# Low-rank products of two token groups side by side in TensorE's array, in a causal-attention and gate kernel on one core

## The chip, the cores and the metric

The kernel runs on one core of a Trainium2 chip. The metric is the device time of one execution in microseconds (us).

## The reference

It takes x [2, 1024, 512] and returns x + s * g. With xn = layernorm(x) over the last axis, s is causal attention with 32 heads of 16 and linear position bias, followed by a projection, and g is the SiLU of a dense layer with two low-rank updates. Only the gate is touched here. It sees the 2048 tokens as 8 groups of 256, and every group has its own pair (A, B), chosen by gate [8, 16]; one more pair (rank 32 too) is shared by all.

```
x = layernorm(hidden)                      # [2048, 512], seen as [8, 256, 512]
A_eff = einsum('bn,nri->bri', gate, lora_A)        # [8, 32, 512]
B_eff = einsum('bn,nor->bor', gate, lora_B)        # [8, 512, 32]
delta = (x @ A_eff.T) @ B_eff.T + (x @ lora_A_shared.T) @ lora_B_shared.T
g = silu(x @ kernel + bias + delta)
s = softmax(q k^T / 16 + alibi, causal) v @ w_proj + b_proj
out = hidden + s * g
```

## The kernel before

Nearly all products are made of f16 pieces: a value is split into a high and a low half, and PASSES lists three products of halves for each. xs holds the normalised tokens, transposed and split, for the whole run. Each engine has its own program; semaphores order them. There is no planner: the order of the work is written out by hand for each engine.

Ahead of the attention steps lies a stage in three parts.

lora_prep (L662) makes the effective low-rank matrices: acat (A of the group and shared A, 64 columns for each group), and with L700 the two halves of B_eff, which VectorE copies to beff (L1353). Semaphore s_le counts VectorE's copies: 9 after the shared rows lbsT (L1346), 10 after the last pieces of acat, 11 and 12 after the halves of beff. SyncE waits for 12 and then issues eight copies of beff's rows to bcat (L520), W_proj (L522, 1 MB), and two copies of the shared rows, repeated for four groups each (L524). bcat, in sc[2] and sc[3], has for each group 64 rows: 32 of its own and 32 shared. Behind them in SyncE's queue stand stack(0, 1) and stack(0, 2) (L479, L484), which bring the pieces of q and k to their places.

The first low-rank stage (L876 to L886) has TensorE compute for each of 8 groups 4 x 3 products with 64 output rows and 256 columns. Group 2i goes to columns 0 to 255 of bank ring[i], group 2i + 1 to columns 256 to 511; all are in partitions 0 to 63. ScalarE evicts a bank in one go (L1133) to axT.

The gate loop (L893) goes over 16 tiles of 128 tokens. Each has 12 products of 128x512 (L902), then one f32 product of 64 rows of axT with the group's bcat (L905), which the profile lists as two records (two passes). Between them stand two pairs of attention maxima (L782, with mask products L793), whose banks fillp, three in turn, VectorE reduces (L1367); there are 54 such fills, which end in tile 13. VectorE scales the tile (z_out, L1413, into one of two buffers), ScalarE takes the SiLU (L1144) and stores it to g_d. TensorE has four banks (ring): at tile i it waits until VectorE has done tile i - 4 (s_z). qk_all (L744) stands behind tiles 3 and 7. At tile 12 VectorE also takes the largest value of W_proj (L1205). Behind the loop TensorE computes the first scores (L819) into the banks of the ring, with four tiles of v (L759) in between, and ScalarE the first exponentials (L1169). L843 is the attention's product with v: f32, with four heads in four parts of 32 columns of the array.

Of the kernel before, what the change touches and what calls it, by code (L numbers as in the profile page):

```python
# [11 lines left out]
ACT = mybir.ActivationFunctionType  # L12

P = 128
BATCH, SEQ, HID = 2, 1024, 512
TOK = BATCH * SEQ
HEADS = 32
HD = HID // HEADS
KT = HID // P
# [4 lines left out]
CH = 512  # L24
# [25 lines left out]
PASSES = [(0, 0), (0, 1), (1, 0)]  # L50
# [6 lines left out]
LORAS, RANK, GROUPS = 16, 32, 8  # L57
GTOK = TOK // GROUPS
NR = LORAS * RANK
RC = 2 * RANK  # L60
# [24 lines left out]
QUARTER = CH // 2  # L85

PER_FFN = 4
FIRST_MAXES = [(0, i) for i in range(NM)] + [(1, i) for i in range(HALF_M)]


# [4 lines left out]
NT = TOK // P  # L95
QK_AT = (3, 7)
NEG_AT = -(-NM // PER_FFN)
INVERSE_AT, NORMAL_AT = (CT, 2), (7, 5)
# [41 lines left out]
def rows_of(half, n):  # L140

    return slice(half * HALF, half * HALF + n)
# [27 lines left out]
def attention_and_gate(nc, x, w_qk, w_v, b_qk, b_v, w_proj, b_proj, gate, w_ffn, b_ffn, lora_a, lora_b,  # L170
                       lora_as, lora_bs, ident_d, ident16_d, identb_d, mask_d, maskb_d, alibi_d, pick_d, ones_d, out):
    ctx = ExitStack()
    with ctx:
        def sb(name, shape, dt):
            return ctx.enter_context(nc.sbuf_tensor(name, shape, dt))

        def sem(name):
            return ctx.enter_context(nc.semaphore(name))
# [4 lines left out]
        g_d = nc.dram_tensor("g_d", [TOK, HID], F32, kind="Internal").ap()  # L183

        xs = sb("xs", [P, HALVES, KT, TOK], F16)
        att = sb("att", [P, KT, TOK], F32)
        qks = [sb(f"qks{i}", [P, 2, PAIRS, SEQ], F16) for i in range(STEPS)]
        sc = [sb(f"sc{i}", [P, 2 * PAIRS, SEQ], F16) for i in range(STEPS)]
# [13 lines left out]
        scale = sb("scale", [P, 6], F32)  # L202
# [3 lines left out]
        ratio = sb("ratio", [P, 1], F32)  # L206
# [36 lines left out]
        ring = [stp[0][:, 0, :], stp[0][:, 1, :], stp[1][:, 0, :], stp[1][:, 1, :]]  # L243
# [26 lines left out]
        s_le = sem("s_le")  # L270
        s_bcat = sem("s_bcat")
        s_wf = sem("s_wf")
        s_ax = sem("s_ax")
        s_axe = sem("s_axe")
        s_ff = sem("s_ff")
        s_z = sem("s_z")
        s_g = sem("s_g")
        s_gst = [sem(f"s_gst{i}") for i in range(3)]
# [49 lines left out]
        def f32view(t):  # L328
            return t[:, :, :].rearrange("p a b -> p (a b)").bitcast(F32)
# [11 lines left out]
        acat = att[:, 3, :].bitcast(F16).rearrange("p (a k g r) -> p a k g r", a=HALVES, k=KT, g=GROUPS)  # L341
        wfs = att[:, 1, :].bitcast(F16).rearrange("p (a k o) -> p a k o", a=HALVES, k=KT)
# [7 lines left out]
        axT = att[:, 0, :]  # L350
        va1 = va[1][:, :, :, :].rearrange("p a b c -> p (a b c)")
        gsel = va1[:, 0:KT * GROUPS * RANK]
        beff = va1[:, 1024:1024 + 2 * HID].rearrange("p (a o) -> p a o", a=2)
        bcat = [f32view(t)[0:RC, :].rearrange("p (g o) -> p g o", g=4) for t in (sc[2], sc[3])]
        wf = probs[0]
        las = raw[0][0:RANK, :]
        lbsT = raw[1][0:RANK, :]
# [5 lines left out]
        g_t = [probs[1 + i // 4][:, i % 4, :] for i in range(8)]  # L363
# [44 lines left out]
        def repeated(a, at, n):  # L408

            return bass.AP(tensor=a.tensor, offset=a.offset, ap=[*a.ap[:at], [0, n], *a.ap[at:]])  # L410
# [8 lines left out]
        def _(sp):  # L419
# [95 lines left out]
            sp.wait_ge(s_ones, 2)  # L515
            stack(0, 0)

            sp.wait_ge(s_le, 12)
            for g in range(GROUPS):
                sp.dma_start(bcat[g // 4][0:RANK, g % 4, :], beff[(g % 4) * RANK:(g % 4 + 1) * RANK, g // 4, :])\  # L520
                  .then_inc(s_bcat, 16)
            sp.dma_start(wp, w_proj.rearrange("(k p) o -> p k o", p=P)).then_inc(s_wp, 16)  # L522
            for t in bcat:
                sp.dma_start(t[RANK:RC, :, :], repeated(lbsT, 1, 4)).then_inc(s_bcat, 16)  # L524
            sp.wait_ge(s_ones, 2 * STEPS)
            stack(0, 1)
            stack(0, 2)
# [109 lines left out]
        def _(pe):  # L637
# [237 lines left out]
            pe.wait_ge(s_le, 12)  # L875
            for i in range(4):  # L876

                for j in range(2):
                    g = 2 * i + j
                    for k in range(KT):  # L880
                        for aa, xa in PASSES:
                            m = pe.matmul(ring[i][0:RC, j * GTOK:(j + 1) * GTOK], acat[:, aa, k, g, :],
                                          xs[:, xa, k, g * GTOK:(g + 1) * GTOK],
                                          start=(k == 0 and (aa, xa) == PASSES[0]),
                                          stop=(k == KT - 1 and (aa, xa) == PASSES[-1]))
                m.then_inc(s_ax, 1)  # L886
# [4 lines left out]

            todo = list(FIRST_MAXES)
            for i in range(NT):  # L893
                g = i * P // GTOK
                if i == 0:
                    pe.wait_ge(s_axe, 4)
                if i >= 4:
                    pe.wait_ge(s_z, i - 3)
                for k in range(KT + 1):
                    if k < KT:  # L900
                        for wa, xa in PASSES:
                            m = pe.matmul(ring[i % 4], xs[:, xa, k, i * P:(i + 1) * P], wfs[:, wa, k, :],  # L902
                                          start=(k == 0 and (wa, xa) == PASSES[0]), stop=False)
                    else:
                        m = pe.matmul(ring[i % 4], axT[0:RC, i * P:(i + 1) * P], bcat[g // 4][:, g % 4, :],  # L905
                                      start=False, stop=True)
                    if todo and k < PER_FFN and k % 2:
                        max_pair(0, *todo.pop(0))
                        todo.pop(0)
                m.then_inc(s_ff, 1)  # L910
                if i in QK_AT:
                    qk_all(2, QK_AT.index(i))
                if i == NEG_AT + 1:
                    neg_part(0)
                if i == NT - 2:
                    assert not todo
                    at_all.append(next_bank(scale_banks, s_bound, Tally()))
                    in_row(1, 2)
# [107 lines left out]
        def _(act):  # L1026
# [103 lines left out]
                qk_out(0, 1, c * CH, CH)  # L1130
            for i in range(4):
                act.wait_ge(s_ax, i + 1)
                act.activation(axT[0:RC, i * CH:(i + 1) * CH], ring[i][0:RC, :], ACT.Identity,  # L1133
                               scale=ratio[0:RC, :]).then_inc(s_axe, 1)
            act.sem_inc(s_exp, 2)
            for i in range(NT):
                if i in QK_AT:
                    qk_out(0, 2, QK_AT.index(i) * CH, CH)
                if i == NEG_AT + 1:
                    neg_out(0)  # L1140
                act.wait_ge(s_z, i + 1)
                if i == 8:
                    act.wait_ge(s_gst[0], 16 * 8)
                act.activation(g_t[i % 8], z_t[i % 2][:, :], ACT.Silu).then_inc(s_g, 1)  # L1144

                act.wait_ge(s_g, i + 1)
                act.dma_start(g_d[i * P:(i + 1) * P, :], g_t[i % 8]).then_inc(s_gst[max(0, i // 4 - 1)], 16)

            def empty(trip, u, n, plan):
                what, *at = EMPTY.get(n, ("",))  # L1150
# [39 lines left out]
            for half, p in enumerate((LAST - 1, LAST)):  # L1190
                act.wait_ge(s_am, p + 1)
                t, hi, lo, bias = pieces_at(p)
# [3 lines left out]
        def _(dve):  # L1196
# [64 lines left out]
            for i in range(4):  # L1261
# [6 lines left out]
                for t in range(4):  # L1268
                    m = dve.bn_aggr(meanvar[:, t, :], stats[:, t, :])
# [27 lines left out]
            for block in range(P // RANK):  # L1297
                rows = slice(block * RANK, (block + 1) * RANK)
                m = dve.tensor_copy(gatep[rows, :].rearrange("p (k g) -> p k g", g=GROUPS),
                                    gateall[rows, :].rearrange("p (g k b) -> p k g b", k=KT, b=P // RANK)[:, :, :, block])  # L1300
# [47 lines left out]
            for k in range(KT):  # L1348
                shared = acat[:, :, k, :, RANK:RC]
                m = pieces_of(shared[:, 0], shared[:, 1], repeated(b[:, k * RANK:(k + 1) * RANK], 1, GROUPS), shared[:, 0])  # L1350
# [55 lines left out]
            dve.wait_ge(s_fixed, 2)  # L1406
            todo = list(FIRST_MAXES)

            def z_out(i):
                dve.wait_ge(s_ff, i + 1)  # L1410
                if i >= 2:
                    dve.wait_ge(s_g, i - 1)
                dve.scalar_tensor_tensor(out=z_t[i % 2][:, :], in0=ring[i % 4], scalar=back[:, 2:3], in1=bfb[:, :],  # L1413
                                         op0=ALU.mult, op1=ALU.add).then_inc(s_z, 1)

            for i in range(NT):
                for j in range(PER_FFN):
                    if todo:
                        max_part(0, todo.pop(0)[1])
                    if len(todo) == len(FIRST_MAXES) - NM and not negs.n:  # L1420
                        for link in range(LINKS):
                            neg_part(0, link)
                    if j == 1 and i:
                        z_out(i - 1)
                    if j == 1 and i == WP_AT:
                        dve.wait_ge(s_wp, 16)
                        largest_to(0, wp.rearrange("p k o -> p (k o)"))
                        dve.sem_inc(s_col, 1)
                    if j == 1 and i == NT - 1:
                        over_row(1, 2)  # L1430
                if i == 0:

                    dve.wait_ge(s_bcat, 16 * (GROUPS + 2))
                    dve.memset(va[1][:, :, :, :].rearrange("p t h (d e) -> p (t h d) e", e=2)[:, :, 1], 1.0)
            z_out(NT - 1)
            dve.wait_ge(s_row, 2 * 2 + 2)
            dve.tensor_copy(bound[:, 5:6], at_all[2][:, P:P + 1]).then_inc(s_bound, 1)
# [258 lines left out]
```

## Time and profile before

| | us |
|---|---|
| median of 3 runs | 715.84 (713.47 to 717.29) |
| profiled execution, time | 713.83 |
| profiled execution, span | 711.8 |
| TensorE busy | 647.1 (91%) |
| VectorE busy | 524.7 (74%) |
| ScalarE busy | 436.3 (61%) |
| GpSimd busy | 177.7 (25%) |

Busy times are of one profiled execution. They are shares over the whole span; the stage that is changed lies between about 57 and 176 us of it, ahead of 16 attention steps that take up the rest. PE is TensorE, PEld its weight loads, DVE VectorE, ACT ScalarE, SPq SyncE's issue of transfers. In the trace stp is the tensor behind the four banks of the ring, att holds axT and acat, sc holds bcat, va holds beff, raw holds the shared rows at first and the scaled tiles later.

### The profile page before, as it was taken

What the parts mean: (1) busy time and instruction counts of PE and PEld (TensorE: products, weight loads), DVE (VectorE), ACT (ScalarE), POOL (GpSimd) and SP (SyncE); (2) the same over time, 40 slices, a digit from 0 to 9 for tenths busy, and PEclk for the clock granted to TensorE, in tenths of its full rate; (3) what the DMA queues carried; (4) which work ended last, traced back from release to release, by engine and by line L of the source; (5) the groups of instructions that cost most, each with busy time, mean ns of one, the idle gap of its engine ahead of it and who ended that gap; (6) DMA issues with size and microseconds to landing.
All of it is one profiled execution on the core that took longest, in us unless ns stands there. A gap on an engine that the chain in (4) does not pass through costs nothing.

```text
span 711.8 us, 17605 instructions
## 1 busy us (share of the span) xinstructions
PE 647.1 (91%) x7385; PEld 325.2 (46%) x7385; DVE 524.7 (74%) x895; ACT 436.3 (61%) x582; POOL 177.7 (25%) x148
## 2 busy tenths in 40 slices
PE   2479989999989999999999999999999998899994
PEld 1257723334444545545454555545454452433341
DVE  6887046673887888788878878887887888765546
ACT  4683111114868777787878778787867777655720
POOL 3577000000262132014203201420330054026000
PEclk9999989999999999999999999999999999999998
DMA  8931331131020221113021111202141122047034
GB/s 318 280 99 47 103 76 46 71 110 60 10 85 12 72 63 41 41 53 92 10 73 50 48 47 45 90 19 74 46 168 38 39 81 76 12 100 245 10 100 178
DMA packets 48710, 57.43 MB, mean 81 GB/s; under 512 B 19632, under 2 KB 26040, under 8 KB 48376
## 3 DMA queue, kind: packets, MB, share of 16 engines
q1 hardware_dynamic: 46328, 52.12, 23.3%
q10 hardware_dynamic: 2304, 4.20, 1.6%
q8 instruction: 59, 0.97, 0.6%
q14 instruction: 19, 0.16, 0.1%
HBM read 29.09 MB, written 9.11 MB: 54 GB/s over the span
## 4 chain that ended last, share of the span: by engine, by line
PE 73%; DVE 13%; DMA 4%; issue 3%; SPq 2%; POOL 2%; ACT 2%; ACTq 0%; DVEq 0%
PE accp L843 17%; PE fillp L744 12%; PE fillp L782 10%; PE stp L819 9%; DVE tops L1367 8%; PE stp L902 6%; PE fillp L759 6%; PE fillp L946 3%; PE stp L827 2%; PE fillp L793 2%; PE stp L905 2%; POOL qks L1546 1%; DMA sc<-inv_d 1%; DMA sc<-raw 1%; SPq L479 1%
## 5 line engine op out<-in xcount | busy, mean ns | idle before, releaser
L1367 DVE TENSOR_REDUCE tops<-fillp 128x4 f32<-128x512 f32 x576 | 371.3, 686 | 125.0 <-PE fillp L782 86.7
L1169 ACT ACTIVATE probs<-stp,exp_scale 128x1024 f32<-128x1024 f32 (+3 forms) x384 | 329.9, 897 | 78.8 <-PE stp L827 60.2
L843 PE MATMUL accp<-probs,va 128*32 128x512 f32 (+3 forms) x1536 | 164.5, 500 | 3.2 <-DVE raw L1403 3.2
L819 PE MATMUL stp<-qks 53*128 53x512 f16 (+3 forms) x768 | 128.4, 330 | 3.5 <-ACT probs L1169 3.4
L782 PE MATMUL fillp<-qks 51*128 51x512 f16 (+3 forms) x832 | 120.0, 315 | 11.2 <-DVE tops L1367 10.7
L744 PE MATMUL fillp<-xs,wqks 128*128 128x256 f16 (+1 forms) x696 | 95.6, 288 | 5.3 <-POOL wqks L1554 5.3
L819 PEld LDWEIGHTS stp<-qks 53*128 53x128 f16 x768 | 37.8, 93 | 97.9 <-issue 60.6
L782 PEld LDWEIGHTS fillp<-qks 51*128 51x128 f16 x832 | 42.5, 93 | 78.1 <-DVE tops L1367 65.9
L744 PEld LDWEIGHTS fillp<-xs,wqks 128*128 128x128 f16 x696 | 64.0, 98 | 30.1 <-issue 12.2
L1535 POOL CAST pieces<-qk 128x512 f16<-128x512 f32 x32 | 19.6, 611 | 210.0 <-ACT qk L1073 210.0
L827 PE MATMUL stp<-maskb,identb 64*128 64x64 bf16 (+1 forms) x1024 | 63.9, 202 | 0.0
L793 PE MATMUL fillp<-identb,maskb 64*128 64x64 bf16 x1024 | 56.4, 189 | 0.0
L827 PEld LDWEIGHTS stp<-maskb,identb 64*128 64x128 bf16 x1024 | 48.8, 95 | 15.6
L1073 ACT ACTIVATE qk<-fillp,bqk,qk_back 128x256 f32<-128x256 f32 (+1 forms) x58 | 34.0, 586 | 35.5 <-PE fillp L744 22.3
L902 PE MATMUL stp<-att,xs 128*128 128x512 f16 x192 | 49.1, 396 | 4.2 <-DMA sc<-raw 4.2
L759 PE MATMUL fillp<-wvs,xs 128*128 128x128 f16 x768 | 48.1, 219 | 3.3 <-DVE tops L1367 3.3
L793 PEld LDWEIGHTS fillp<-identb,maskb 64*128 64x128 bf16 x1024 | 45.6, 95 | 10.6 <-issue 0.3
L1144 ACT ACTIVATE probs<-raw 128x512 f32<-128x512 f32 x16 | 10.1, 629 | 64.7 <-DVE raw L1413 64.7
L843 PEld LDWEIGHTS accp<-probs,va 128*32 128x32 f32 x1536 | 30.4, 108 | 42.3 <-issue 27.7
L759 PEld LDWEIGHTS fillp<-wvs,xs 128*128 128x128 f16 x768 | 43.1, 98 | 6.5 <-DVE tops L1367 5.2
L1554 POOL TENSOR_TENSOR wqks<-wqk,wqks 128x512 f16<-128x512 f32 x8 | 9.5, 1183 | 114.8 <-ACT wqks L1045 114.8
L1538 POOL TENSOR_TENSOR pieces<-qk,pieces 128x512 f16<-128x512 f32 x32 | 37.0, 1157 | 2.6
(147 smaller groups left out, 537.2 us busy)
## 6 DMA issues: line engine op xcount, KB each, us to landing
qks<-pieces SPq DMA_DIRECT2D x192, 64.0 KB
g_d<-probs ACTq DMA_DIRECT2D x16, 256.0 KB, 2.0
att<-raw SPq DMA_DIRECT2D x32, 128.0 KB
sc<-inv_d SPq DMA_DIRECT2D x7, 512.0 KB
probs<-in_L_attn_hidden_states SPq DMA_DIRECT2D x2, 1024.0 KB, 11.3
att<-w_qk SPq DMA_DIRECT2D x1, 2048.0 KB, 12.1
wqk<-w_qk SPq DMA_DIRECT2D x8, 256.0 KB, 3.0
xs<-g_d SPq DMA_DIRECT2D x2, 1024.0 KB, 8.9
```

Source lines behind the costliest of these rows:

```text
L744: m = pe.matmul(bank[:, 0:n], wqks[g][:, wa, k, :], xs[:, xa, k, b * SEQ + lo:b * SEQ + lo + n], start=(k == 0 and (wa, xa) == PASSES[0]), ...
L759: m = pe.matmul(bank[:, t * P:(t + 1) * P], xs[:, xa, k, (b * QT + tt + t) * P:(b * QT + tt + t + 1) * P], wvs[:, wa, k, :], start=(k == 0 ...
L782: m = pe.matmul(to[half][:, at:at + w], q_of(u, half, ROWS_MAX, pair, t * P, (t + 1) * P), k_of(u, half, ROWS_MAX, pair, first * P, first ...
L793: m = pe.matmul(to[half][:, lo:lo + HALF], maskb[rows, e, :], identb[rows, e, e * HALF:(e + 1) * HALF], start=False, stop=(e == 1))
L819: m = pe.matmul(stp[pairs.n % 2][:, j, 0:w], k_of(u, j, ROWS_ALL, pair, kb * P, (kb + 1) * P), q_of(u, j, ROWS_ALL, pair, (c + 1) * CH - w ...
L827: m = pe.matmul(stp[pairs.n % 2][:, j, 0:own], identb[rows, e, :], maskb[rows, e, 0:own], start=False, stop=(e == 1))
L843: m = pe.matmul(accp[VC * h:VC * (h + 1), CH - w:CH], va[b][:, kb, g * HG + h, :], probs[(exps.n // 2 - 1) % 3][:, h, 0:w], start=(kb == 0 ...
L902: m = pe.matmul(ring[i % 4], xs[:, xa, k, i * P:(i + 1) * P], wfs[:, wa, k, :], start=(k == 0 and (wa, xa) == PASSES[0]), stop=False)
L1073: act.activation(qk[:, lo:lo + n], bank[:, 0:n], ACT.Identity, bias=bqk[g][:, 0:1], scale=qk_back[:, 0:1])\
L1169: act.activation(buf[:, 2 * pair:2 * pair + 2, 0:w], stp[i % 2][:, :, 0:w], ACT.Exp, scale=exp_scale[:, 0:1]).then_inc(s_exp, 1)
L1367: dve.tensor_reduce(tops[:, at:at + CT], bank[:, :].rearrange("p (s n) -> p s n", n=P), AX.X, ALU.max)\
L1538: pool.tensor_tensor(pieces[:, 1, part], qk[:, part], pieces[:, 0, part], ALU.subtract).then_inc(s_lo, 1)
```

## The change

Three things are changed together.

1. In the first low-rank stage the products of groups 2i and 2i + 1 alternate. The even group writes partitions 0 to 63 and the odd one 64 to 127 of the same 256 columns of bank i. axT so has 128 partitions and half as many columns, and an eviction is 128x256 instead of 64x512.
2. bcat has the even groups in rows 0 to 63 and the odd ones in rows 64 to 127, all in sc[2]. The gate tiles go in the order 0, 2, 1, 3, 4, 6, 5, 7, ..., so that a pair of tiles has an even and an odd group. The second-stage products of both come behind the second tile's dense products, one in the array's upper and one in its lower 64 rows. VectorE's z_out runs two tiles behind instead of one.
3. SyncE issues the shared rows first (after count 9), then four copies for each half of beff (after 11 and 12), then W_proj.

```diff
+GATE_ORDER = [4 * i + t for i in range(TOK // P // 4) for t in (0, 2, 1, 3)]
...
-        bcat = [f32view(t)[0:RC, :].rearrange("p (g o) -> p g o", g=4) for t in (sc[2], sc[3])]
+        bcat = f32view(sc[2]).rearrange("p (g o) -> p g o", g=GROUPS // 2)
...
-            sp.wait_ge(s_le, 12)
-            for g in range(GROUPS):
-                sp.dma_start(bcat[g // 4][0:RANK, g % 4, :], beff[(g % 4) * RANK:(g % 4 + 1) * RANK, g // 4, :])\
-                  .then_inc(s_bcat, 16)
+            sp.wait_ge(s_le, 9)
+            for j in range(2):
+                sp.dma_start(bcat[j * RC + RANK:(j + 1) * RC, :, :], repeated(lbsT, 1, GROUPS // 2)).then_inc(s_bcat, 16)
+            for half in range(2):
+                sp.wait_ge(s_le, 11 + half)
+                for r in range(4):
+                    g = 4 * half + r
+                    lo = g % 2 * RC
+                    sp.dma_start(bcat[lo:lo + RANK, g // 2, :], beff[r * RANK:(r + 1) * RANK, half, :]).then_inc(s_bcat, 16)
             sp.dma_start(wp, w_proj.rearrange("(k p) o -> p k o", p=P)).then_inc(s_wp, 16)
-            for t in bcat:
-                sp.dma_start(t[RANK:RC, :, :], repeated(lbsT, 1, 4)).then_inc(s_bcat, 16)
...
-                for j in range(2):
-                    g = 2 * i + j
-                    for k in range(KT):
-                        for aa, xa in PASSES:
-                            m = pe.matmul(ring[i][0:RC, j * GTOK:(j + 1) * GTOK], acat[:, aa, k, g, :],
+                for k in range(KT):
+                    for aa, xa in PASSES:
+                        for j in range(2):
+                            g = 2 * i + j
+                            m = pe.matmul(ring[i][j * RC:(j + 1) * RC, 0:GTOK], acat[:, aa, k, g, :],
...
-                for k in range(KT + 1):
-                    if k < KT:
-                        for wa, xa in PASSES:
-                            m = pe.matmul(ring[i % 4], xs[:, xa, k, i * P:(i + 1) * P], wfs[:, wa, k, :],
-                                          start=(k == 0 and (wa, xa) == PASSES[0]), stop=False)
-                    else:
-                        m = pe.matmul(ring[i % 4], axT[0:RC, i * P:(i + 1) * P], bcat[g // 4][:, g % 4, :],
-                                      start=False, stop=True)
-                    if todo and k < PER_FFN and k % 2:
+                for k in range(KT):
+                    for wa, xa in PASSES:
+                        pe.matmul(ring[i % 4], xs[:, xa, k, tile * P:(tile + 1) * P], wfs[:, wa, k, :],
+                                  start=(k == 0 and (wa, xa) == PASSES[0]), stop=False)
+                    if todo and k % 2:
...
-                m.then_inc(s_ff, 1)
+                if i % 2:
+                    for n in (i - 1, i):
+                        g, at = GATE_ORDER[n] // 2, GATE_ORDER[n] % 2 * P
+                        rows = rows_of(g % 2, RC)
+                        pe.matmul(ring[n % 4], axT[rows, g // 2 * GTOK + at:g // 2 * GTOK + at + P], bcat[rows, g // 2, :],
+                                  start=False, stop=True).then_inc(s_ff, 1)
...
-                act.activation(axT[0:RC, i * CH:(i + 1) * CH], ring[i][0:RC, :], ACT.Identity,
-                               scale=ratio[0:RC, :]).then_inc(s_axe, 1)
+                act.activation(axT[:, i * GTOK:(i + 1) * GTOK], ring[i][:, 0:GTOK], ACT.Identity,
+                               scale=ratio[:, :]).then_inc(s_axe, 1)
...
-                    if j == 1 and i:
-                        z_out(i - 1)
+                    if j == 1 and i >= 2:
+                        z_out(i - 2)
...
+            z_out(NT - 2)
             z_out(NT - 1)
```

## Rows read from the trace of the kernel before

**Rows 1.** The page: TensorE's busy time, and the chain that ended last by engine.

```profile
PE 647.1 (91%) x7385; PEld 325.2 (46%) x7385; DVE 524.7 (74%) x895; ACT 436.3 (61%) x582; POOL 177.7 (25%) x148
...
PE 73%; DVE 13%; DMA 4%; issue 3%; SPq 2%; POOL 2%; ACT 2%; ACTq 0%; DVEq 0%
```

**Rows 2.** The chain in order of time (start, length, what), 77 to 106 us.

```profile
77.51 0.58 SPq L520
...
83.90 8.27 DMA sc<-raw
...
92.41 2.72 PE stp L902 x6
...
95.67 2.67 PE stp L902 x6
...
99.72 1.40 PE stp L902 x6
...
103.23 0.86 PE stp L905 x2
104.09 1.40 PE stp L902 x6
```

**Rows 3.** Windows: length, busy PE, PEld, DVE, ACT, POOL, clock, DMA share, GB/s.

```profile
77.50:88.20 10.70, 10.66 (x96) 10.40 (x96) 0.00 (x0) 2.05 (x3) 0.00 (x0) 1.00 0.55 145
88.20:92.40 4.20, 0.00 (x1) 0.02 (x1) 0.00 (x0) 1.97 (x2) 0.00 (x0) 0.88 1.09 234
92.40:98.60 6.20, 6.19 (x25) 1.79 (x27) 1.29 (x2) 0.00 (x0) 0.00 (x0) 0.53 0.31 63
```

**Rows 4.** Line L882: durations in ns (least, median, most), first and last start.

```profile
L882 PEld LDWEIGHTS stp<-xs,att x96: 106/110/110, 77.5 to 87.8; 128*64 128x64 f16 x96
L882 PE MATMUL stp<-xs,att x96: 272/273/297, 77.5 to 87.9; 128*64 128x256 f16 x96
```

**Rows 5.** TensorE's timeline at products that share the array, and L905.

```profile
101.06 0.39 PE L782 MATMUL fillp<-qks 51*128 51x512 f16 x2
...
103.07 1.02 PE L905 MATMUL stp<-sc,att 64*128 64x512 f32 x2
104.03 1.47 PE L902 MATMUL stp<-att,xs 128*128 128x512 f16 x6
...
187.95 1.06 PE L843 MATMUL accp<-probs,va 128*32 128x512 f32 x8
```

**Rows 6.** ScalarE's evictions by line: durations in ns (least, median, most).

```profile
L1133 ACT ACTIVATE att<-stp,ratio x4: 683/683/683, 80.4 to 88.2; 64x512 f32<-64x512 f32 x4
...
L1073 ACT ACTIVATE qk<-fillp,bqk,qk_back x58: 547/565/780, 38.2 to 571.6; 128x256 f32<-128x256 f32 x52, 128x512 f32<-128x512 f32 x6
```

**Rows 7.** Timelines of VectorE and of SyncE's queue, 64 to 73 us.

```profile
67.26 0.67 DVE L1346 COPY raw<-stp 32x512 f32<-32x512 f32 x1
...
71.49 0.68 DVE L1353 COPY va<-stp 128x512 f32<-128x512 f32 x1
...
64.49 0.78 SPq L484 DMA_DIRECT2D qks<-alibi_d  x2
```

**Rows 8.** Transfers issued from 55 to 100 us: count, KB, us to landing.

```profile
sc<-va SPq DMA_DIRECT2D x8, 64.0 KB, 2.0
sc<-raw SPq DMA_DIRECT2D x2, 256.0 KB, 7.9
```

**Rows 9.** VectorE's timeline at tile 12.

```profile
155.78 1.29 DVE L1367 TENSOR_REDUCE tops<-fillp 128x4 f32<-128x512 f32 x2 [1.37 <-PE fillp L782]
...
157.64 2.28 DVE L1205 TENSOR_REDUCE largest<-sc 128x1 f32<-128x2048 f32 x1
```

**Rows 10.** Timelines of TensorE and ScalarE, tile 13 to the first scores.

```profile
160.90 0.39 PE L782 MATMUL fillp<-qks 51*128 51x512 f16 x2 [0.97 <-DVE tops L1367]
...
175.76 0.34 PE L819 MATMUL stp<-qks 53*128 53x384 f16 x2 [0.45 <-ACT probs L1169]
...
172.22 0.63 ACT L1144 ACTIVATE probs<-raw 128x512 f32<-128x512 f32 x1 [3.21 <-DVE raw L1413]
...
174.59 2.12 ACT L1169 ACTIVATE probs<-stp,exp_scale 128x1024 f32<-128x1024 f32 x2
```

More of the change, by code:

```diff
@@ L893, in _ @@
             for i in range(NT):
-                g = i * P // GTOK
+                tile = GATE_ORDER[i]
                 if i == 0:
@@ L1146, in _ @@
                 act.wait_ge(s_g, i + 1)
-                act.dma_start(g_d[i * P:(i + 1) * P, :], g_t[i % 8]).then_inc(s_gst[max(0, i // 4 - 1)], 16)
+                tile = GATE_ORDER[i]
+                act.dma_start(g_d[tile * P:(tile + 1) * P, :], g_t[i % 8]).then_inc(s_gst[max(0, i // 4 - 1)], 16)
             def empty(trip, u, n, plan):
```

## The prediction

> **What bounds the kernel now.** I began with the page's head [rows 1]. The reader is to see that TensorE is busy for 91% of the span, and that the chain that ended last is 73% TensorE. A change that gives work back to TensorE, or takes a hole out of its time, is therefore worth its full length as long as the hole or the work lies on that chain. The edits touch only the stretch from about 68 to 176 us, so I then read the chain in order of time there [rows 2]. It shows four things. From 77.5 us the chain doesn't run through TensorE but through SyncE's queue: ten issues (eight of L520, L522, the first of L524), 77.51 to 83.90 us and so 0.64 us each, and then 8.27 us until the last shared rows have landed, behind the 1 MB of W_proj. TensorE meanwhile does the first low-rank stage (L882), is through at about 88.2 us, and stands still until 92.41 us. Then comes the gate loop, all TensorE, with L905 in each tile, 0.86 us in the shortest piece shown. At its end the chain leaves TensorE at 171.4 us: VectorE's last L1413, ScalarE's SiLU, its store's issue, a table load and the first exponential, 3.2 us until L1169 starts, and TensorE waits at 175.76 us for that [rows 10].
>
> The clock is the third view [rows 3]. It is 1.00 while L882 runs, 0.88 over the idle 4.2 us, and 0.53 from 92.4 to 98.6 us, that is nearly all at the lower of its two levels (1.2 GHz). The chain's first two stretches of L902 have 2.72 and 2.67 us where later ones have 1.40 [rows 2]. So the wait for the rows costs twice: 4.2 us of standing still, and a slow first tile behind it.
>
> **Part 1, the first stage's products side by side.** L882 issues 96 products of 64 output rows and 256 columns, one by one in 10.67 us, thus 0.109 us each from start to start, which is their streaming time, as the weight loads of 0.110 us lie under them [rows 4]. The new order alternates between the halves j = 0 and 1 of the array's columns. Whether these run together no row shows for this form. The nearest are the 32-column products of L843: eight passes of 128x512 f32 take 1.06 us, while two passes of the same length at L905 take 1.02 us [rows 5]. So four column parts cost nearly what one costs. Bounds for a pair of L882: 0.109 us (fully together) and 0.218 us (not at all). I take 0.116, one stream and 7 ns, since L843's first passes are spread over the small excess that its 1.06 us has over 1.02. Sum: 48 x 0.116 = 5.6 us, so the stage ends at 77.54 + 5.6 + 0.15 (the last product's tail) = 83.3 us.
>
> ScalarE's evictions (L1133) are 0.68 us each for 512 elements a partition. Now they have 256 elements in all 128 partitions. L1073, the same kind of eviction, takes 0.56 us at 256 and 0.78 at 512 [rows 6], so half the length saves 0.21: 0.47 us. The gate loop waits for the fourth: 83.3 + 0.47 = 83.8 us.
>
> **Part 2, the copies into bcat.** This decides whether 83.8 us holds. The shared rows' two issues move to the ninth count of s_le, the copy L1346 that ends at 67.9 us; SyncE's queue is free from 65.3 us, after stack(0, 0) [rows 7]. Four issues for half 0 follow L1353's first copy, done at 72.2 us, and end by 74.8. Only four are left behind the second copy, at 77.5 us: 4 x 0.64 = 2.6, to 80.1 us, and each lands 2.0 us after issue [rows 8], so at 82.1 us. The shared rows are under way from 69.2 us (67.9 and two issues) on; even at the 8.3 us that they took at worst behind W_proj they are there by 77.5. So bcat is complete 1.7 us before ScalarE lets the loop go, and the last waiter changes from a DMA to ScalarE. What is passed: W_proj's issue comes at 80.1 us, four issues behind 77.51 instead of eight, and stack(0, 1) follows at 80.7, where before two more issues lay between; both are earlier. W_proj is read only at tile 12 and the stack at tile 9. The loop starts at 83.8 instead of 92.41 us: **8.6 us** gained.
>
> TensorE's hole shrinks from 4.2 to about 0.5 us. Its clock was 1.00 from 77.5 us on, although TensorE had stood still for the 0.7 us of L1353's copy just before, and fell in the course of the 4.2 us hole [rows 3]. So I expect no slow first tile. The first tile takes 99.72 - 92.41 = 7.3 us on the chain, the second, with the same products, 104.09 - 99.72 = 4.4 us [rows 2]: **2.9 us** gained.
>
> **Part 3, the second stage's products side by side.** L905 is one f32 product in two passes, 0.96 us from its start at 103.07 to the L902 at 104.03 [rows 5]; the chain gives it 0.86 [rows 2], and I take 0.95. There are 32 records, 16 products, thus 15.2 us. In the new form two products of 64 rows, upper and lower half, follow each other once for two tiles. Bounds: 0.95 us for both (together) and 1.90 (one behind the other). Rows of both kinds exist nearby: the f16 products of 51 rows in two halves (L782, 51x512 x2) take 0.39 us, where six full ones in turn take 1.47 us, so about 0.22 us from one start to the next and 0.37 for the last [rows 5]; in turn the two would take 0.6, so row halves run together; and L843 shows f32 passes of several products packed together. I take 0.97. The saving is 15.2 - 8 x 0.97 = 7.4 us.
>
> Here the Trainium skill speaks against the change. The row first: in L843 eight passes of four products take 1.06 us [rows 5], which fits only if the four first passes run together and the four second ones after them. "TensorE: Matmul & The Clock Gate", section "The mechanism" (Part 3), says that matmuls start and end strictly in program order. If the two passes of a product stand next to each other in that order, a pair would need three passes, not two, and the sum would be some 3 us smaller; that is rival A. This case's L843 doesn't agree with it unless the passes are already interleaved in the program.
>
> **Who takes over when TensorE gets faster.** VectorE has four reductions (L1367) and one L1413 for a tile. Two reductions and L1413 take 1.86 us from start to start, of which the two have about 1.2 (1.29 to their very end) [rows 9]: 1.86 + 1.2 = 3.1 us. TensorE's tile was 4.4 us and will be 3.9 on average. It is less even, though: between the tiles of a pair no L905 stands any more, so that pairs of maxima arrive 1.7 us apart (1.40 us of L902 and the pair itself), for which VectorE needs 1.2, or 1.86 with L1413 in between. It falls behind by 0.15 and catches up in the next gap. TensorE needs two of three banks for a pair, so it waits only for the first reduction of the pair before, which is done. One place is different: at tile 12 VectorE also reduces W_proj (L1205, 2.28 us) and TensorE already waits 0.97 us there [rows 9, 10]. The moment it goes on is VectorE's, so the 0.94 us of L905 that lay between tiles 12 and 13 turns into waiting. I take that off: 7.4 - 0.9 = **6.5 us** gained. Waiting for s_z one tile later (z_out(i - 2)) costs nothing: TensorE at tile i asks for tile i - 4, which VectorE does in its turn i - 2.
>
> **The tail.** Both L1413 of the last pair now come behind TensorE's last product. VectorE starts them 0.66 us apart, and ScalarE has the SiLU and the store's issue of tile 14 in between. Before: product's end at 171.43 (the SiLU of tile 15 starts at 172.22, and L1413's 0.74 us and 0.05 lie ahead of it), exponential at 174.59 [rows 10]. After, from the product's end: L1413 at 0 and 0.66, first SiLU 0.76 to 1.39, issue to 1.75, second SiLU from about 1.77 instead of 0.79. TensorE's cover, v_part's 48 products, was already used up (it waits for the exponential at 175.76). So **1.0 us** is lost, at least 0.7 (the L1413 alone).
>
> **Sum**: 8.6 + 2.9 + 6.5 - 1.0 = 17.0 us. Against the profiled execution: span 711.8 - 17.0 = 694.8 us, time 713.83 - 17.0 = 696.8 us. The median of the runs lies 2.0 us above the profiled one, so 698.8; I say 699. After 176 us nothing is tied to a time: the attention steps are the same and TensorE-bound, so that the shift reaches the end.
>
> **Rivals.**
> A. The two f32 passes of a product aren't interleaved with the other's. A pass is 0.43 us (half of the 0.86). A pair of L905 takes 3 x 0.43 + 0.1 = 1.4 us instead of 0.97, 0.43 x 8 = 3.4 more: 702.2 us. For it: L905's two products each carry a semaphore of their own, L843's only the last. Against it: L843. If they didn't overlap at all, the loss would be 0.93 x 8, less what tile 12 already gives up: about 705.3 us.
> B. The column halves of L882 don't run together. The stage ends at 88.2 us, the loop starts at 88.7, 4.9 us later: 703.7 us. Against it stands L843; for it, that two weight loads of 0.110 us must then fit into one stream of 0.109. Both A and B: 707 us.
> C. Another transfer takes the place of the wait: the last four copies land as slowly as L524's, 8.3 us after issue, at 88.4 us. Then the start gains only 4.0 us, 4.6 less, and the hole of 5 us leaves the clock low (2.9 lost): 17.0 - 4.6 - 2.9 = 9.5 gained, 706.3 us. Against it: L520's eight land in 2.0 us each, and W_proj stands behind them now.
> D. The other side: alternating between column halves lets each product leave the array before the next starts. A record of L882 is 0.273 us from start to end [rows 4], so the stage takes 96 x 0.273 = 26.2 us, the loop starts at 104.3 us, 11.9 late, and 11.9 - 2.9 - 6.5 + 1.0 = 3.5 slower: 719.3 us. It decides (slower than before) from 0.237 us a product. Against it: L843 and L782 change parts of the array with every product and overlap.
>
> **Chances.** The forecast 0.72; A 0.10 (0.02 of it without any overlap); B 0.07; A and B 0.02; C 0.04; D 0.03; the last 0.02 are for no change that can be measured. The forecast's own range is 696 to 701: the pair at 0.109 instead of 0.116 gives 0.3, tile 12 without loss 0.9, the tail 0.7 to 1.5, uneven arrivals at VectorE up to 1 us the other way, and the runs of before lie 1.9 us around their median. To hold A and B as well the range goes to 705; below, 694.5. Changes under 0.5% (3.6 us) can't be told from none here. All but D and the last case are faster by more: faster 0.95, same 0.02, slower 0.03.
>
> **What would show it.** L882: 96 records in about 5.7 us, and L1133 with 128x256 at 0.47 us. TensorE's idle time ahead of L902 under 1 us, released by ScalarE's L1133, and not by a DMA; if a DMA is named, C. The clock at 1.00 from 77.5 us on; the first L902 stretch at 1.4 instead of 2.7 us. L905's products as x4 in 1.0 to 1.1 us; 1.4 would be A, 1.9 no overlap. A wait of nearly 2 us for L1367 behind L1205. SiLU of the last tile about 1.8 us behind the last product. The gate loop should take 68 to 69 us instead of 79. The forecast is wrong if VectorE's turns, rather than TensorE's products, set the loop's period: then waits for L1367 would stand in every pair and not only at tile 12.

## The result, and the profile after

| | before | changed |
|---|---|---|
| median of 11 runs each | 714.63 us (712.22 to 717.29) | 710.14 us (704.71 to 714.16) |
| ratio, 95% interval | | 0.992 (0.9897 to 0.9943) |
| profiled execution, span | 711.8 us | 704.5 us |

The change makes the kernel 0.8% faster, about 5.7 us by the ratio, where 17 us were forecast; 710.14 us lies above the range. In the profiled executions the first exponential of the attention steps starts at 167.84 instead of 174.59 us [rows 10], 6.75 us earlier. So 10 of the 17 us are lost inside the stage, and can be found there. A small part lies elsewhere: the changed kernel's profiled execution took 706.54 us, and the median lies 3.6 us above it, where the forecast had added 2.0.

Most of the steps came as forecast. The chain in order of time shows the first stage's 96 products in 5.45 us, then ScalarE's eviction, then the loop at 83.67 us (forecast 83.8) with its first stretch at full speed, 1.45 us instead of 2.72 [rows 2]. The shared rows, now issued first, land 3.4 us after their issue (median) instead of 7.9 [rows 8].

```profile
77.57 5.45 PE stp L887 x96
83.05 0.48 ACT att L1139
83.67 1.45 PE stp L906 x6
```

The second-stage products of two tiles, four records, take hardly more than the two of one did (1.02 us in [rows 5]). In all eight pairs the first passes of both products start within 0.02 us of each other, and the second passes 0.43 to 0.53 us later, again within 0.02 us. TensorE's timeline, once within the loop and once at its end:

```profile
98.68 1.10 PE L915 MATMUL stp<-sc,att 64*128 64x512 f32 x4
...
162.50 1.13 PE L915 MATMUL stp<-sc,att 64*128 64x512 f32 x4
```

But the loop, from 83.67 us to the end of the last L915 at 163.68, lasts 80.0 us and not 68 to 69. The waits of TensorE in it and just behind it (us in total, times, longest) name two releasers that were in none of the waits of before, ScalarE's evictions L1079 (of qk_all's product) and L1094 (of neg_part's). The last two lines are the wait at the tail and the one at the loop's start:

```profile
PE fillp L787 <- ACT qk L1079: 5.0, 2, 2.5
PE fillp L787 <- ACT negmaxT L1094: 2.0, 1, 2.0
PE fillp L787 <- DVE tops L1374: 1.7, 1, 1.7
PE stp L824 <- ACT probs L1176: 1.5, 1, 1.5
PE stp L906 <- ACT att L1139: 0.7, 1, 0.7
```

The first hole in the chain in order of time. TensorE has made tile 4's first pair of maxima. Its next pair lacks a bank of fillp, which holds qk_all's product since 102.5 us. ScalarE could have evicted it (L1079) at once, but in its program the SiLU of tile 2 stands ahead, and that waits for VectorE's L1420 of tile 2. This used to come in VectorE's turn 3 and now comes in turn 4, behind these very maxima:

```profile
103.77 0.32 PE fillp L787 x2
...
104.26 0.54 issue
104.80 0.68 DVE tops L1374
105.48 0.67 DVE raw L1420
106.17 0.64 ACT probs L1150
106.83 0.33 ACTq L1154
107.26 0.79 ACT qk L1079
108.09 0.39 PE fillp L787 x2
108.48 2.67 PE stp L906 x6
```

The same happens at tile 8 and, with neg_part's bank, at tile 11. TensorE's timeline:

```profile
108.09 0.39 PE L787 MATMUL fillp<-qks 51*128 51x512 f16 x2 [2.54 <-ACT qk L1079]
...
130.75 0.39 PE L787 MATMUL fillp<-qks 51*128 51x512 f16 x2 [2.48 <-ACT qk L1079]
...
144.50 0.23 PE L787 MATMUL fillp<-qks 51*128 51x128 f16 x2 [1.96 <-ACT negmaxT L1094]
```

0.4 us behind the end of the first hole and 1.5 us behind that of the third the clock falls to its lower level (1.2 GHz) for 3.4 us each; behind the second it doesn't (windows: length, busy PE, PEld, DVE, ACT, POOL, clock, DMA share, GB/s):

```profile
108.50:111.90 3.40, 3.40 (x19) 1.20 (x20) 1.29 (x2) 0.00 (x0) 1.36 (x2) 0.50 0.03 7
...
146.00:149.40 3.40, 3.40 (x9) 0.85 (x9) 0.60 (x2) 0.00 (x0) 0.00 (x0) 0.50 0.30 80
```

The reader can close the account. The holes are 2.54 + 2.48 + 1.96 = 7.0 us; half of 2 x 3.4 us is 3.4 us of lost clock. 80.0 - 7.0 - 3.4 = 69.6 us, against 79.0 - 2.9 = 76.1 us for the loop before (92.41 to 171.4 us) without its slow first tile. That is the forecast 6.5 us for the second stage. 17.0 - 7.0 - 3.4 = 6.6 us, where 6.75 was read. This account is of one execution; how much clock a run loses differs from run to run.

### The profile page after: what moved, and what is told of

It reads as the page before. It is cut to its first block, busy times and chain, and to the rows that moved or that the text cites. A ratio compares the mean times of both kernels' runs of the same rounds, so it can differ in the third digit from the quotient of the medians.

```text
span 704.5 us, 17605 instructions
## 1 busy us (share of the span) xinstructions
PE 634.0 (90%) x7385; PEld 318.1 (45%) x7385; DVE 523.9 (74%) x895; ACT 434.9 (62%) x582; POOL 177.8 (25%) x148
## 4 chain that ended last, share of the span: by engine, by line
PE 71%; DVE 14%; DMA 4%; SPq 3%; issue 3%; ACT 3%; POOL 2%; ACTq 0%; DVEq 0%
PE accp L848 17%; PE fillp L749 12%; PE fillp L787 10%; PE stp L824 9%; DVE tops L1374 8%; PE stp L906 6%; PE fillp L764 5%; PE fillp L952 3%; PE stp L832 2%; SPq L481 2%; PE fillp L798 2%; POOL qks L1554 1%; DMA sc<-inv_d 1%; PE stp L915 1%; PE stp L705 1%
## 5 line engine op out<-in xcount | busy, mean ns | idle before, releaser
L824 PE MATMUL stp<-qks 53*128 53x512 f16 (+3 forms) x768 | 128.1, 329 | 4.8 <-ACT probs L1176 4.7
L749 PE MATMUL fillp<-xs,wqks 128*128 128x256 f16 (+1 forms) x696 | 95.6, 288 | 5.3 <-POOL wqks L1562 5.3
L824 PEld LDWEIGHTS stp<-qks 53*128 53x128 f16 x768 | 37.7, 93 | 98.5 <-issue 58.9
L1079 ACT ACTIVATE qk<-fillp,bqk,qk_back 128x256 f32<-128x256 f32 (+1 forms) x58 | 33.9, 585 | 31.8 <-PE fillp L749 16.6
```

The lines of the kernel that those rows point to most:

```text
L749: m = pe.matmul(bank[:, 0:n], wqks[g][:, wa, k, :], xs[:, xa, k, b * SEQ + lo:b * SEQ + lo + n], start=(k == 0 and (wa, xa) == PASSES[0]), ...
L824: m = pe.matmul(stp[pairs.n % 2][:, j, 0:w], k_of(u, j, ROWS_ALL, pair, kb * P, (kb + 1) * P), q_of(u, j, ROWS_ALL, pair, (c + 1) * CH - w ...
L1079: act.activation(qk[:, lo:lo + n], bank[:, 0:n], ACT.Identity, bias=bqk[g][:, 0:1], scale=qk_back[:, 0:1])\
```

## The experiments

All times are medians, with the ratio to the kernel before, run on the same chip, and its 95% interval. Three groups of kernels ran, each with its own runs of the kernel before: the first four below (median before 714.24 us), evict_wp13, evict_single and stage1_in_turn (714.37 us), and late_stores (715.63 us). Across groups the ratios are compared. A profiled execution is one of several runs and can lie above or below their median.

**evict_earlier: ScalarE's three evictions one SiLU earlier.**

```diff
-                if i in QK_AT:
-                    qk_out(0, 2, QK_AT.index(i) * CH, CH)
-                if i == NEG_AT + 1:
+                if i + 1 in QK_AT:
+                    qk_out(0, 2, QK_AT.index(i + 1) * CH, CH)
+                if i == NEG_AT:
                     neg_out(0)
```

> The changed kernel, with ScalarE's three evictions of the shared fillp banks (L1079 for qk_all behind tiles 3 and 7, L1094 for neg_part) placed one SiLU earlier in its program. Theory 1, the order on ScalarE: z_out now runs two tiles behind, so these evictions stand behind a SiLU whose input VectorE makes only after TensorE has begun the next tile, and TensorE's next pair of maxima lacks their bank. With the evictions one place earlier the holes of 2.54, 2.48 and 1.96 us at tiles 4, 8 and 11 go, and the stretches at the low clock behind them: the loop takes 69 to 70 us instead of 80, the span is 694 to 695 us, the time 696 to 697 us (ratio to before about 0.975), and the runs lie as close together as those of before. Theory 2, VectorE falls behind because pairs of maxima arrive unevenly: the holes stay, released by L1374, and the span is 703 to 705 us. Theory 3, the low clock is what costs and comes from elsewhere: the holes go but the low stretches stay, span 697 to 699 us.

698.39 us (697.54 to 702.0), ratio 0.9781 (0.9754 to 0.9807): 12 us less than the changed kernel by the medians, 10 by the ratios (0.9781 and 0.992), with three evictions placed earlier in ScalarE's program. The waits of TensorE in the loop:

```profile
PE fillp L787 <- DVE tops L1374: 1.9, 1, 1.9
PE stp L906 <- ACT att L1139: 0.7, 1, 0.7
```

All three holes are gone and only the foreseen wait behind W_proj's reduction is left. ScalarE evicts at once when TensorE has made qk_all's product:

```profile
99.04 0.63 ACT L1150 ACTIVATE probs<-raw 128x512 f32<-128x512 f32 x1 [2.95 <-DVE raw L1420]
99.70 0.33 ACTq L1154 DMA_DIRECT2D g_d<-probs  x1
102.61 0.78 ACT L1079 ACTIVATE qk<-fillp,bqk,qk_back 128x512 f32<-128x512 f32 x1 [2.94 <-PE fillp L749]
```

The loop takes 71.4 us (83.70 to 155.14). One stretch at the low clock is left in it, now behind the 1.9 us wait:

```profile
83.20:145.40 62.20, 59.79 (x389) 23.82 (x390) 44.28 (x71) 10.39 (x16) 3.53 (x4) 1.00 0.27 91
145.40:148.80 3.40, 3.40 (x8) 0.79 (x7) 1.42 (x3) 0.63 (x1) 0.00 (x0) 0.50 0.21 75
```

71.4 - 1.7 = 69.7 us at full clock, as in the account above. Theory 2, that VectorE falls behind because the pairs of maxima come unevenly, falls: their spacing is untouched, and no wait is left but the one at tile 13. Theory 3 falls in its place, since the stretches behind the holes at tiles 4 and 11 went with the holes. The median is 1.4 to 2.4 us above the expected 696 to 697. The profiled execution has 1.7 us from the stretch behind tile 13, which the expectation had left out. Its span, 699.6 us, misses the expected 694 to 695 by more: the third pair of scores (L824) starts 8.5 us earlier than in the changed kernel (160.52 and 169.01 us), but the span is only 4.9 us shorter. Far behind the stage this execution has another 6.8 us at the low clock, which costs 3.4 us, and the changed kernel's has none there (granted clock 0.51 from 612.8 to 619.6 us; 1.00 from 160 to 698 us in the changed kernel's).

**lag_alone: only z_out two tiles behind, on the kernel before.**

```diff
-                    if j == 1 and i:
-                        z_out(i - 1)
+                    if j == 1 and i >= 2:
+                        z_out(i - 2)
...
+            z_out(NT - 2)
             z_out(NT - 1)
```

> The kernel before, with nothing changed but VectorE's z_out two tiles behind instead of one. Theory 1: the same three holes appear at tiles 4, 8 and 11 (2 to 2.5 us each, released by ScalarE's evictions), 7 us in all, 1.0 us at the tail and 0 to 3 us of low clock: slower by 8 to 11 us, 723 to 726 us. Theory 2 (uneven arrivals): they aren't uneven here, as L905 stands in every tile; only the tail's 1.0 us, 716 us.

726.79 us, ratio 1.0157 (1.0125 to 1.0189), 11 to 12.5 us slower, and so above the expected 8 to 11. The same three holes stand in TensorE's timeline, to 0.02 us of the same length:

```profile
120.46 0.61 PE L782 MATMUL fillp<-qks 51*128 51x512 f16 x2 [2.53 <-ACT qk L1073]
...
146.37 0.39 PE L782 MATMUL fillp<-qks 51*128 51x512 f16 x2 [2.48 <-ACT qk L1073]
...
163.44 0.23 PE L782 MATMUL fillp<-qks 51*128 51x128 f16 x2 [1.97 <-ACT negmaxT L1088]
```

What the expectation had too low is the clock. In this execution all three holes, the second too, have a stretch at 1.2 GHz with them:

```profile
120.30:127.10 6.80, 6.64 (x25) 2.30 (x26) 2.15 (x4) 0.10 (x1) 1.76 (x2) 0.50 0.08 27
147.60:151.00 3.40, 3.40 (x10) 0.92 (x10) 1.39 (x5) 0.00 (x0) 0.62 (x1) 0.50 0.13 43
164.70:168.10 3.40, 3.40 (x9) 0.84 (x8) 0.58 (x1) 0.00 (x0) 0.00 (x0) 0.50 0.31 82
```

Half of 13.6 us is 6.8 us; 1.2 us go off, as the slow first tile costs 1.7 us here and 2.9 in the kernel before. 7.0 + 6.8 - 1.2 = 12.6 us, where the stretch from the loop's start to the third pair of scores is 12.3 us longer (95.6 and 83.35 us).

So neither the pairing of tiles nor the products side by side are needed for the holes. z_out's lag makes them, and with ScalarE's order mended they go: cause and place are both shown. The expected 1.0 us at the tail didn't come here: TensorE waits 0.45 us for the exponential as before, since tile 14's product is made, and so scaled, before tile 15's. The tail's loss belongs to the pairing, not to the lag.

**issue_alone: only SyncE's issues in the new order, in the old layout.**

```diff
-            sp.wait_ge(s_le, 12)
-            (eight copies of beff, W_proj, two copies of lbsT)
+            sp.wait_ge(s_le, 9)
+            (two copies of lbsT; then for each half: sp.wait_ge(s_le, 11 + half), four copies of beff; W_proj)
```

> The kernel before, with nothing changed but SyncE's issues: shared rows first, each half of beff as it is ready, then W_proj. Prediction's terms: the first stage still ends at 88.2 us, its last eviction 0.7 us later, so the loop starts at 88.9 instead of 92.4 us (3.5 us) and at the full clock (2.9 us): 6.4 us less, 708 us. Rival: the clock falls all the same, 711 us. Rival: another of SyncE's or POOL's transfers ends as late, no change.

710.28 us, ratio 0.9942 (0.9919 to 0.9964). TensorE's timeline: the loop starts on ScalarE's word, and the first stretch is at full clock.

```profile
77.86 10.67 PE L883 MATMUL stp<-xs,att 128*64 128x256 f16 x96 [0.79 <-DVE va L1354]
89.39 1.46 PE L903 MATMUL stp<-att,xs 128*128 128x512 f16 x6 [0.86 <-ACT att L1134]
```

In the trace 3.0 us come from the start and 2.8 from the first tile (89.39 to 93.89, 4.5 us, instead of 7.3), 5.8 us. The ratio gives 4.1 (2.6 to 5.8), less than the expected 6.4, and the median, 710.28 us, lies nearer to the rival's 711 than to 708. The trace excludes that rival for this execution: the clock is 1.00 from 89.4 to 170 us. The span is 5.1 us shorter than before; why the runs gain less than the stage does stays open. The order of eleven issues alone so equals most of the changed kernel's net gain.

**first_stage_alone: the first stage side by side, but the old order of issues, one product behind each tile and z_out one tile behind.** The second diff is for PE's second stage:

```diff
+            (SyncE: wait for 12, eight copies of beff, W_proj, two copies of lbsT)
...
-                if i % 2:
-                    for n in (i - 1, i):
+                (the product of tile i behind tile i)
```

> The first-stage products side by side (and the layout of bcat and the tile order that belong to them), but SyncE's issues as in the kernel before, each tile's second-stage product behind its own tile, and z_out one tile behind. The stage ends at 83 us, but the last shared rows still land at about 92 us: the loop starts at 92 us and nothing is gained, 714 to 716 us; the longer hole ahead (9 us) could add some tenths of low clock. Rival: the halves side by side are worth their 5 us by themselves, 710 us.

714.10 us, ratio 1.0001 (0.998 to 1.0021). The stage is through in 5.4 us and TensorE then stands for 8.8:

```profile
77.64 5.43 PE L884 MATMUL stp<-xs,att 128*64 128x256 f16 x96 [0.78 <-DVE va L1355]
91.83 2.72 PE L903 MATMUL stp<-att,xs 128*128 128x512 f16 x6 [8.76 <-DMA sc<-raw]
```

Halving this work was worth nothing as long as a transfer ended last. The start is 0.6 us earlier than before. That isn't the shorter stage: the issue of the last-ending copy comes no earlier (its transfer begins at 84.00 us, before at 83.90), but the transfer takes 7.58 instead of 8.27 us.

**evict_wp13: evict_earlier, with W_proj's reduction at tile 13.**

```diff
-WP_AT = 12
+WP_AT = 13
```

> evict_earlier and W_proj's largest value taken at tile 13 instead of 12 (WP_AT = 13), when the last pair of maxima has been made and TensorE no longer needs VectorE's banks. The wait of 1.9 us for L1374 at tile 13 goes, and with it the low-clock stretch that evict_earlier has from 145.4 to 148.8 us (L906 1.98 instead of 1.47, L915 2.08 instead of 1.13 us): 1.9 to 3.4 us less than evict_earlier, 695 to 696.5 us. Rival: the reduction now delays VectorE's z_out and over_row, and in_row behind tile 14 waits for it: same as evict_earlier.

695.75 us (694.1 to 700.0), ratio 0.9739 (0.9709 to 0.9769). Between the loop's first product (83.87 us) and the end of the last L915 (151.75) are 67.9 us; no wait and no low clock is left in it. From its start to the third pair of scores (L824) it is 3.6 us shorter than evict_earlier (73.3 and 76.8 us), 1.9 for the wait and 1.7 for the clock; the median is 2.6 us less, 3.0 by the ratios, within the expected 1.9 to 3.4.

**evict_single: evict_earlier, each tile's second-stage product behind its own tile.**

```diff
-                if i % 2:
-                    for n in (i - 1, i):
-                        ...
+                g, at = GATE_ORDER[i] // 2, GATE_ORDER[i] % 2 * P
+                rows = rows_of(g % 2, RC)
+                pe.matmul(ring[i % 4], axT[rows, ...], bcat[rows, g // 2, :], start=False, stop=True).then_inc(s_ff, 1)
```

> evict_earlier with each tile's second-stage product directly behind its own tile again; order of tiles, row halves and the two-tile distance of z_out are kept. This measures the side-by-side execution alone: 16 stretches of 0.95 us instead of 8 of 0.95 to 1.0, less the 0.9 us that the wait for W_proj's reduction gives back at tile 13: 6.5 us more than evict_earlier, 705 us. Rival: the two products hardly gain by standing together, below 2 us.

707.43 us, ratio 0.9893 (0.9863 to 0.9922). 16 stretches are back, and TensorE's timeline at the end shows

```profile
84.75 1.46 PE L906 MATMUL stp<-att,xs 128*128 128x512 f16 x6 [0.66 <-ACT att L1137]
...
159.88 1.12 PE L913 MATMUL stp<-sc,att 64*128 64x512 f32 x2
```

The loop takes 76.2 us, at full clock, against 69.7 for evict_earlier at full clock: 6.5 us, the forecast term to a tenth. By the medians the difference is 9.0 us, by the ratios 8.0, and 707.43 us is above the expected 705. The spans of the two profiled executions differ by 5.4 us. Of that 1.05 us lies ahead of the first stage (it starts at 78.66 and 77.61 us), 3.8 between the loop's start and the third pair of scores (6.5, less 1.7 us of low clock and 1.0 at the tail that evict_earlier has), and 0.5 behind that. The rest of the 9.0 is in which executions were profiled: evict_earlier's (701.6 us) lies 3.2 us above its median, this one's (707.01 us) 0.4 below. Both have the clock at its lower level for some microseconds in the attention steps, this one near 208 and 590 us, evict_earlier near 613. Why one execution has more of them than another is open.

**stage1_in_turn: evict_earlier, the first stage's products of the even group first, then the odd group's.**

```diff
-                for k in range(KT):
-                    for aa, xa in PASSES:
-                        for j in range(2):
+                for j in range(2):
+                    for k in range(KT):
+                        for aa, xa in PASSES:
```

> evict_earlier with the first stage's products of the even group first and then those of the odd group, on the same two column halves, so that no two neighbours can run together. The stage takes 10.5 instead of 5.4 us, and its end is what the loop waits for: it starts at 88.7 instead of 83.7 us, 5.0 us more than evict_earlier, 703.5 us.

701.24 us, ratio 0.9803 (0.9769 to 0.9837): 2.9 us more than evict_earlier by the medians, 1.6 by the ratios, whose intervals overlap. The trace is the firmer reading: the loop starts at 86.00 instead of 83.70 us, 2.3 us later and not 5. My expectation was wrong on the point that it was made for: the products do run together, partly.

```profile
77.52 7.82 PE L887 MATMUL stp<-xs,att 128*64 128x256 f16 x96 [0.79 <-DVE va L1360]
```

Windows of half a microsecond of these products alone (length, busy PE and records, busy PEld and records, clock, DMA share, GB/s). A record counts in each window that it overlaps, and one lasts 0.27 us, so that of the 8 in the second window three had started in the first:

```profile
77.50:78.00 0.50, 0.48 (x5) 0.48 (x6) 1.00 0.00 0
78.00:78.50 0.50, 0.50 (x8) 0.50 (x7) 1.00 0.00 0
78.50:79.00 0.50, 0.50 (x11) 0.50 (x10) 1.00 0.52 127
```

At 0.109 us each, 4.6 products start one behind the other in half a microsecond, as in the first window. In the third 8 start (11 less the 3 that were running). The starts of the single records show the pattern: 0, 0.13, 0.24, 0.35, 0.46, 0.57, 0.68, 0.79, 0.90 us are one stream, then comes a start only 0.005 us behind the ninth, and for the next 0.33 us two streams run, each with 0.109 us from start to start. In the program twelve products of the even group stand ahead of the odd group's twelve. A record doesn't name its half of the array, but no half starts products faster than one in 0.109 us [rows 4], so the odd half began when the even one had started nine, ahead of three that were issued before it. The same repeats every 0.90 us: of each twelve products, three run beside the next twelve's first three.

**late_stores: evict_wp13, the last two stores issued behind the first exponentials.**

```diff
+                    if i < NT - 2:
+                        store_gate(i)
...
+                        if trip == u == n == 0:
+                            store_gate(NT - 2 + pair)
```

> evict_wp13 with ScalarE's issues of the last two gate stores (0.33 us each, with some hundredths of waiting) moved behind the first two exponentials. If the tail is the chain last L915, L1420 twice, SiLU, store issue, SiLU, store issue, table load, exponential, as the prediction has it, then TensorE's wait of 1.48 us at L824 shrinks by 0.7 to 0.8 us, and the first stretch of the steps starts that much earlier against the last L915. The time of the whole, 695 us, can move by no more, which a measurement can't tell. Rival: VectorE's second L1420 is what ends last, the wait shrinks by 0.35 us only.

695.70 us, ratio 0.9726 (0.9692 to 0.9761), the same as evict_wp13 as far as it can be told. ScalarE's queue issues the two stores at 154.24 and 155.99 us, during the table load and the first exponential. TensorE's wait shrinks from 1.48 to 0.73 us:

```profile
156.68 0.34 PE L824 MATMUL stp<-qks 53*128 53x384 f16 x2 [0.73 <-ACT probs L1181]
```

So the tail is the chain that the prediction described, store issues included.

## Why the prediction was wrong, step by step

- **What bounds, first stage, copies, start of the loop**: right. 5.45 us for 5.6, eviction 0.47 us, start at 83.67 for 83.8. The last waiter is ScalarE, not a DMA. stage1_in_turn shows the alternation itself to be worth 2.3 us of start (86.00 against 83.70), not the 4.9 of rival B: on two halves even blocks of twelve in turn overlap by three products.
- **The slow first tile**: right: the first stretch takes 1.45 instead of 2.72 us, and in issue_alone, which has the old tiles, the first tile is 2.8 us shorter (forecast 2.9).
- **Second stage, 6.5 us**: right. From a pair's start to the next product are 0.95 to 1.07 us, where 0.97 was taken; the four records last 1.02 to 1.13 us. Rival A, and with it the rule of the Trainium skill ("TensorE: Matmul & The Clock Gate", "The mechanism") on strict program order, isn't borne out: the first passes of both products start within 0.02 us and the second ones 0.43 us or more later, and in stage1_in_turn the tenth start, 0.005 us behind the ninth, is of a product that is thirteenth in the program. For the f32 passes the records alone don't exclude the reservation that I had made, that they stand interleaved in the program already; for the f16 products of stage1_in_turn the kernel's loops exclude it.
- **The tail, -1.0 us**: right (the exponential starts 4.16 us behind the last product instead of 3.18).
- **The failed step** is the sentence "Waiting for s_z one tile later (z_out(i - 2)) costs nothing". I followed the one counter that TensorE waits for by name. z_out also feeds ScalarE's SiLU, and ScalarE took its work in the order of its program here: behind the SiLU stand qk_out and neg_out, and behind these the banks of fillp. The ring of three was in the argument, but only with VectorE as the one who frees it. What the runs showed in place of nothing: 7.0 us of holes and, in the profiled execution, 3.4 us of clock; with the lag alone, 11 to 12.5 us for the whole kernel. None of the rivals named it; the closest, VectorE's turns as the period, was told by "waits for L1367 in every pair", which didn't come.
- **Tile 13's wait**: right, 1.73 us for "nearly 2". I hadn't counted that such a wait can take the clock with it: 1.7 us in evict_earlier, nothing in the changed kernel's profiled execution.
- **"After 176 us nothing is tied to a time"**: true of the work, but not of its time. From the third pair of scores to the end the ten profiled executions take 535.5 to 539.6 us. The two longest (evict_single and evict_earlier) have 6.8 us at the low clock in there, but stage1_in_turn has none and takes 537.3, so the clock isn't all of it. The spread of the changed kernel's runs, 9.5 us, was not in the range.

## What to carry to other kernels

When a producer is moved one turn later, list for each engine that consumes it everything that stands behind the consumer in its program, and ask who waits for that: the cost was on a bank two steps away from the semaphore that looked like the only one. When a transfer ends last, order its queue first; work that lies beside it gains nothing until then (first_stage_alone 1.0001, issue_alone 0.9942). Measure a stage by its own length in the trace where the whole kernel's median also carries the clock's stretches.

## What the runs showed of the hardware that was not expected

Matmuls for different halves of the array's columns didn't all start in the order in which they were issued: with twelve of one half ahead of twelve of the other, the second twelve began when nine of the first had started. The 96 products took 7.82 us, between the 5.43 us of alternating ones and the 10.67 us of one half alone.

Holes of 2 to 2.5 us in TensorE's work are sometimes followed by a stretch at 1.2 GHz and sometimes not. In the changed kernel's profiled execution the holes of 2.54 and 1.96 us were, by 3.4 us each, and the one of 2.48 us wasn't; in lag_alone's all three were, by 6.8, 3.4 and 3.4 us. A wait of 1.9 us was in evict_earlier, one of 1.7 us in the changed kernel wasn't. A stretch of 3.4 us costs 1.7 us where TensorE is what bounds. Where it isn't, the low clock costs nothing that can be seen: over its first 50 us evict_earlier's execution had a mean clock of 0.83 and the changed kernel's 1.00, and their first stages start at 77.61 and 77.57 us.

So a run's mean granted clock says little of its time. In the 11 runs of the changed kernel it lies between 0.994 (704.7 and 704.8 us) and 0.972 (710.1 us), but 0.978 came with 705.7 us and 0.984 with 710.5. These runs spread over 9.5 us, the 11 of the kernel before beside them over 5.1. The six of evict_wp13, without the holes, had 0.989 to 0.996 and spread over 5.9 us; the six of late_stores, without them too, had 0.979 to 0.993 and spread over 4.3. That the holes cause the wider spread is plausible but wasn't tested by itself.
